# Four instruction orders of a decoder layer written anew, and one row turned in another PSUM bank

## The chip, the cores and the metric

The kernel runs on all 8 cores of one Trainium2 chip, in two dies of four cores. Every core runs the same program on its own share of the query rows; the cores don't exchange anything. The metric is the device time of the slowest core in microseconds: 127.73 us is the median of 3 runs before the change (127.01 to 128.74). Lower is better.

## The reference, cut to what matters

One sandwich layer on x of 1024 rows by 512: causal attention with 32 query heads and 8 key heads of width 16, then a gated feed-forward part with integer weights. The norms have no weights.

```python
def layernorm(x): return (x - mean(x)) / sqrt(var(x) + 1e-5)

h = layernorm(x)
q, k, v = h @ Wq.T, h @ Wk.T, h @ Wv.T          # 32 heads of 16; 8 heads of 16; 8 heads of 16
q, k = rope(q), rope(k)
attn = softmax(causal(q @ k.T / 4)) @ v         # each key head serves 4 query heads
x = x + layernorm(attn @ Wo.T)

h = layernorm(x)
gate = h @ (gate_wq * gate_scale[:, None]).T    # 1792 wide, integers from -128 to 127
up   = h @ (up_wq * up_scale[:, None]).T
y = (silu(gate) * up) @ (down_wq * down_scale[:, None]).T
out = x + layernorm(y)
```

## The kernel before, in words

Each core computes the keys and values of all 1024 rows, but the queries, the attention and the feed-forward part of its own 128 rows only (every eighth row of x). Products of fp32 numbers are made of a high and a low part: `hi` is the number rounded to fp32r, `lo` the rest, and a product is the sum of hi x hi, lo x hi and hi x lo.

No scheduler is at work. Each of the four engines PE, ACT, DVE and POOL runs through a list of steps (`PE_STEPS`, `ACT_STEPS`, `DVE_STEPS`, `POOL_STEPS`), strictly in the order of its list. Before a step an engine waits for the semaphores that the step needs; whatever stands behind a waiting step waits too. The function `schedule()` (line 84) writes the lists in a loop over nine row tiles and a loop over eight key heads. SP issues the loads of x, the attention weights and the scales in a fixed order.

**The projections.** `SEQ` names nine tiles of 128 rows: the key tiles 0 to 4, the core's own rows, and the key tiles 5 to 7. The steps below carry the tile's place s in this sequence (0 to 8; 5 is the core's own tile), or the key tile t (0 to 7).

- `LN`, `MEAN`, `VAR` (DVE): statistics of a tile of x. `LN` on POOL: the inverse root. `XN` (DVE): x minus its mean.
- `XT` (PE): x turned, four transposes. `XH` (ACT): high part of it, copied from PSUM. `XL` (DVE): low part.
- `PJ` (PE): 12 matmuls of the projection. `PO` (ACT): its result scaled and copied out (two instructions, v and k; for the own tile one, q_raw).
- `KR` (POOL): the rotation of the keys, four instructions. `KH` (ACT) and `KL` (DVE): high and low part of the rotated keys. `KT` (PE): keys turned. `KE` (ACT): turned keys copied out into `kT`.
- `QR`, `QL` (DVE), `QH` (ACT): the same for the two halves of the queries. `QT` (PE): 16 transposes of the queries into four banks. `QE` (ACT and DVE): copies of these into `qT`, by pair of heads.
- `WKV`, `WQ` (ACT, DVE, POOL): weights split into high and low parts.

**The scores.** `S.g.part` (PE) computes scores of key head g, and `S.g.part` on DVE adds the mask and takes the maximum over the keys; each head has three parts, and two PSUM slots take turns. `MP.g` (DVE) splits the maxima, `M.g` turns them (PE) and puts them into `qT` (ACT), `ST.g.b` computes the scores again, turned and less the maximum (PE), and their exponentials (ACT). `PV.u.b` is the product with v of four heads, `OC.u` copies it out, `B.u` turns it and divides it by the sums. `AX`, `WO`, `Y1`, `X2`, `XU` lead to the feed-forward part through the output projection, the residual and the second norm.

**The look at the weights.** The feed-forward weights are integers that the kernel takes as exact in fp32r. Whether that holds is looked up at run time: `LOOK.k` squares a piece of 128x1024 weights and keeps the largest square or their sum, on ACT nine pieces (line 677), on DVE twelve (line 812). `MOST` takes the largest of these by partition, PE turns the column (line 1097), `TURNED` takes its largest, `FLAG` compares, and PE, DVE and SP read the flag (`LARGE`) before they choose the fast or the slow feed-forward part. A look has to wait until its weights have landed:

```python
act.wait_ge(gu_loaded[a // (2 * HT * BANK)], 16)
```

Looks 0 to 2 on DVE and look 0 on ACT read group 0 of the gate and up weights; looks 1 to 4 on ACT read group 1. POOL issues the loads of the four groups as steps `GU.0` to `GU.3` (2048 KB each, the last 1024 KB), and that of the down weights as `DOWN` (3584 KB). `WO_SPLIT` (POOL) splits the output weights.

**`WARM.n.b`** is n matmuls of zeros into bank b, which keep TensorE's clock up. 

## Time and profile before

| | |
|---|---|
| median of 3 runs | 127.73 us (127.01 to 128.74) |
| the profiled execution, slowest core | 127.62 us |
| its span, first to last instruction (core 4) | 125.7 us |
| spans of the eight cores | 124.0 to 125.7 us |
| busy: PE, DVE, ACT, POOL | 84%, 75%, 55%, 33% |
| chain that ended last | PE 49%, DVE 27%, DMA 8%, no visible wait 6%, ACT 4% |
| loaded by one core | 17.62 MB, 142 GB/s over the span |

The 1.9 us between the span and the device time lie around the program. The page's 40 slices are 3.14 us each: the DMA engines are busy from slice 2 to slice 20, up to 63 us, and DVE and PE change places as the busier engine. On the profile's time axis the projections end near 41 us, the scores and the product with v near 86 us, the feed-forward part begins at 98.7 us and the last store ends at 125.7 us. Shares of busy time are averages over these stages; the sections below go by single rows.

### The profile page before, as it was taken

Reading aid. Unit: us, or ns where it says so; the run is one execution under the profiler, and the core shown is the slowest. Engines: PE = TensorE matmul, PEld = TensorE weight load, DVE = VectorE, ACT = ScalarE, POOL = GpSimd, SP = SyncE. Lnnn points to the kernel's source line nnn. Section 1 sums busy time; section 2 is a strip of 40 time slices with the busy share of each in tenths; the row PEclk is TensorE's granted clock in tenths of the full one; section 3 lists DMA queues with packets and bytes.
Section 4 is the critical chain, followed back from the end, with each engine's and each line's share of the span. In section 5 each row is a group of like instructions: output and inputs, shape, how many; then the busy total and the mean of one; then the engine's idle time right before and its main releaser. Section 6 shows DMA issues by size and latency. Waiting matters only on the chain.

```text
span 125.7 us, 2119 instructions; the slowest of 8 cores (124.0 to 125.7 us)
## 1 busy us (share of the span) xinstructions
...
## 2 busy tenths in 40 slices
...
GB/s 90 192 297 265 294 317 248 150 277 314 336 344 323 342 339 339 394 310 310 146 5 0 0 0 5 0 3 0 5 0 0 5 8 0 0 0 0 0 0 83
DMA packets 3900, 18.04 MB, mean 144 GB/s; under 512 B 688, under 2 KB 1456, under 8 KB 2992
## 3 DMA queue, kind: packets, MB, share of 16 engines
...
q8 instruction: 7, 0.11, 0.4%
...
HBM read 17.62 MB, written 0.26 MB: 142 GB/s over the span
## 4 chain that ended last, share of the span: by engine, by line
PE 49%; DVE 27%; DMA 8%; issue 6%; ACT 4%; SPq 2%; DVEq 0%; POOL 0%; ACTq 0%
PE bank L957 27%; PE score L957 15%; DMA x_sb<-x 8%; DVE score L795 8%; DVE stats L721 3%; PE score L973 3%; SPq L473 2%; DVE wq_lo L761 2%; DVE xn L752 2%; PE bank L1056 2%; PE bank L973 2%; DVE m_hl L801 2%; DVE looked_dve L812 2%; DVE xT_lo L779 2%; ACT k_st L643 1%
## 5 line engine op out<-in xcount | busy, mean ns | idle before, releaser
L524 POOL TENSOR_TENSOR rstd<-var_eps,expo 128x1 f32<-128x1 f32 x12 | 8.2, 680 | 67.0 <-DVE var_eps L729 66.9
L795 DVE CUSTOM_DVE_ANT_0 score<-score,mask_sb 128x512 f32<-128x512 f32 (+3 forms) x32 | 25.7, 847 | 2.0 <-PE score L957 1.9
L664 ACT ACTIVATE prob<-bank 128x512 f32<-128x512 f32 (+2 forms) x40 | 19.8, 558 | 5.3 <-PE bank L957 4.8
L957 PE MATMUL bank<-no_data 128*128 128x512 bf16 x42 | 13.8, 447 | 3.0 <-issue 1.6
L957 PE MATMUL score<-kT,qT 128*128 128x512 f32 (+1 forms) x48 | 15.3, 399 | 1.1 <-issue 0.8
L957 PE MATMUL bank<-qT,kT 128*128 128x512 f32 (+3 forms) x64 | 16.0, 339 | 0.2 <-ACT qT L656 0.2
L957 PEld LDWEIGHTS bank<-qT,kT 128*128 128x128 f32 x64 | 10.6, 191 | 3.2 <-ACT prob L664 1.5
L973 PE MATMUL bank<-ident_sb,xn 128*128 128x128 f32 x36 | 7.2, 333 | 5.2 <-DVE xn L752 3.2
L973 PEld LDWEIGHTS bank<-ident_sb,xn 128*128 128x128 f32 x36 | 4.8, 166 | 8.2 <-DVE xn L752 5.4
L957 PEld LDWEIGHTS score<-kT,qT 128*128 128x128 f32 x48 | 7.3, 190 | 3.9 <-issue 3.6
L677 ACT ACTIVATE looked<-w_gu_first 128x1024 bf16<-128x1024 f32 x9 | 9.5, 1057 | 0.2
L957 PE MATMUL bank<-prob,v_sb 128*32 128x448 f32 (+7 forms) x128 | 9.0, 410 | 0.0
L957 PEld LDWEIGHTS bank<-no_data 128*128 128x128 bf16 x45 | 4.1, 109 | 7.9 <-issue 5.4
L957 PE MATMUL bank<-late_sb 128*128 128x64 bf16 x64 | 8.8, 199 | 0.0
L721 DVE BATCH_NORM_STATS2 stats<-x_sb 128x6 f32<-128x512 f32 x8 | 5.5, 687 | 4.4 <-DMA x_sb<-x 4.4
L812 DVE CUSTOM_DVE_ANT_0 looked_dve<-w_down 128x1024 bf16<-128x1024 f32 x7 | 8.1, 1219 | 0.0
L618 ACT CAST xT_hi<-bank 128x512 fp32r<-128x512 f32 x9 | 5.3, 586 | 4.2 <-PE bank L973 4.2
L656 ACT CAST qT<-bank 2x512 fp32r<-2x512 f32 x8 | 4.6, 574 | 5.1 <-PE bank L1056 5.0
L779 DVE TENSOR_TENSOR xT_lo<-bank,xT_hi 128x512 fp32r<-128x512 f32 x9 | 6.2, 687 | 1.0 <-ACT xT_hi L618 1.0
L692 ACT ACTIVATE gate_sb<-gate_sb,rstd 128x512 f32<-128x512 f32 (+1 forms) x4 | 2.7, 670 | 7.3 <-DVE gate_sb L875 7.2
L957 PE MATMUL bank<-w_gu_first,x2T_hi 128*128 128x512 f32 x24 | 6.7, 399 | 0.0
L973 PE MATMUL bank<-ident_sb,k_st 128*128 128x128 f32 x32 | 5.0, 278 | 1.7 <-DVE k_st L775 1.7
...
## 6 DMA issues: line engine op xcount, KB each, us to landing
w_gu_first<-ffn_gu POOLq DMA_DIRECT2D x3, 2048.0 KB, 18.1
...
wq_raw<-w_q SPq DMA_DIRECT2D x1, 1024.0 KB, 10.3
...
```

What stands on the lines that cost most here:

```text
L524: nc.gpsimd.tensor_tensor(rstd[:, slot:slot + 1], var_eps[:, slot:slot + 1], expo[:], ALU.pow).then_inc(rstd_ready, 1)
L618: nc.scalar.copy(xT_hi[:, s % 2].rearrange("p k q -> p (k q)"), bank[TURNED[s % 2]][:]).then_inc(xhi_ready, 1)
L656: nc.scalar.copy(qT[first:first + 2, g], bank[SHIFTED[turn % 3]][0:2]).then_inc(shifted_read, 1)
L664: nc.scalar.activation(prob[:, g % CG, PROB_AT[b]:PROB_AT[b + 1]], bank[SHIFTED[turn % 3]][:, ST_FIRST[b]:ST_FIRST[b] + ST_WIDTH[b]], ACT. ...
L677: nc.scalar.activation(looked[:, 0:width], look_at(LOOKS[k]).bitcast(F32), ACT.Square, accum_out=squares[:, k:k + 1]).then_inc(look_ready, 1)
L692: nc.scalar.activation(gate_sb[:, n % 2, 0:width], gate_sb[:, n % 2, 0:width], ACT.Silu, scale=rstd[:, RES:RES + 1]).then_inc(silu_ready, 1)
L721: nc.vector.bn_stats(stats[:, slot], src).then_inc(stats_ready, 1)
L779: nc.vector.tensor_tensor(xT_lo[:, s % 2].rearrange("p k q -> p (k q)"), bank[TURNED[s % 2]][:], xT_hi[:, s % 2].rearrange("p k q -> p (k ...
L795: op = nc.vector.tensor_tensor_reduce(sc, sc, mask_sb[:, S - width:S], 1.0, -3 * BIG, ALU.add, ALU.max, rowmax[:, g, qb:qb + 1])
L812: nc.vector.tensor_tensor_reduce(looked_dve[:, k % 2], piece, piece, 1.0, 0.0, ALU.mult, ALU.max, squares[:, at:at + 1]).then_inc(dve_look ...
L957: return nc.tensor.matmul(o, l, r, start=start, stop=stop)
L973: op = nc.tensor.transpose(b[:, P * k:P * (k + 1)], source(k), ident_sb[:])
```

## The change

Every engine executes the same operations on the same data, apart from the matmuls of zeros: there were 9 + 2 ahead of the second transposes and 12 in the first part of the scores, and there are now 15 and 9; ahead of `WO` there are 4 in place of 3, and behind it 2 + 6 + 2 in place of 5 + 5. `schedule()` is gone; the four lists are written out. The column of `MOST` is now turned in bank 7 in place of bank 0, and PE waits ahead of it for the last exponential.

```diff
-def schedule():
-    pe, act, dve, pool = [], [], [], []
...
-PE_STEPS, ACT_STEPS, DVE_STEPS, POOL_STEPS = schedule()
+def steps(text):
+    def part(p):
+        return tuple(int(b) for b in p.split("+")) if "+" in p else int(p) if p.isdigit() else p
+    return [tuple(part(p) for p in word.split(".")) for word in text.split()]
...
+PE_STEPS = steps("""
+WARM.15.5 XT.0 XT.1 PJ.0 XT.2 PJ.1 XT.3 KT.0 PJ.2 XT.4 PJ.3 KT.1 XT.5 PJ.4 KT.2 XT.6 PJ.5 KT.3 XT.7 XT.8 PJ.6 KT.4
+PJ.7 PJ.8 KT.5 QT S.0.1 S.1.1 KT.6 KT.7 S.0.2 S.1.2 S.0.3 WARM.8.6 S.1.3 WARM.1.6 M.0 S.2.3 S.2.2 ST.0.0 ST.0.1
...
+ACT_STEPS = steps("""
+WKV XH.0 XH.1 WQ.0 WQ.1 PO.0 XH.2 KH.0 PO.1 WQ.2 WQ.3 XH.3 KH.1 KE.0 PO.2 PO.3 XH.4 KH.2 XH.5 KE.1 KE.2 XH.6 KH.3
+PO.4 LOOK.0 XH.7 PO.5 KH.4 PO.6 XH.8 KE.3 KE.4 KH.5 PO.7 PO.8 QH.0 QH.1 KH.6 QE.0.0 QE.2.0 KH.7 KE.5 QE.2.1 QE.3.0
...
+ST.7.1 ST.7.2 LOOK.5 ST.7.3 LOOK.6 ST.7.4 OC.1 LOOK.7 AX LOOK.8 XU SILU
...
+LOOK.5 LOOK.6 LOOK.7 LOOK.8 LOOK.9 LOOK.10 B.0 B.1 AX LOOK.11 MOST Y1_STATS TURNED FLAG Y1 X2_STATS X2 XU
...
+POOL_STEPS = steps("""
+LN.0 WKV.1 LN.1 LN.2 KR.0 LN.3 GU.0 KR.1 LN.4 KR.2 LN.5 KR.3 LN.6 LN.7 KR.4 LN.8 KR.5 GU.1 LATE GU.2 KR.6 KR.7 GU.3
...
                 elif kind == "TURNED":
                     dve.wait_ge(turned_ready, 1)
-                    nc.vector.tensor_reduce(most[:], bank[0][0:1, 0:P], AX_X, ALU.max).then_inc(most_all_ready, 1)
+                    nc.vector.tensor_reduce(most[:], bank[SHIFTED[2]][0:1, 0:P], AX_X, ALU.max).then_inc(most_all_ready, 1)
...
                 elif kind == "MOST":
                     pe.wait_ge(most_ready, 1)
-                    nc.tensor.transpose(bank[0][0:1, 0:P], w_most[:], ident_sb[:]).then_inc(turned_ready, 1)
+                    pe.wait_ge(shifted_read, len(SHIFTED_AT))
+                    nc.tensor.transpose(bank[SHIFTED[2]][0:1, 0:P], w_most[:], ident_sb[:]).then_inc(turned_ready, 1)
```

How the lists move instructions is seen at three places. The first is ACT in the second half of the projections. `k_raw` is the end of a `PO`, `kT` is `KE`, `k_st` is `KH`, `xT_hi` is `XH`, and `q_raw` is `PO.5`, the own tile. Before, from `PO.4` to `PO.6`:

```order
L632 ACTIVATE k_raw<-score,rstd 128x128 [waits krot_ready]
L637 CAST kT<-bank 128x4x128 [waits kt_done]
L643 CAST k_st<-k_rot 128x8x32 [waits kt_done,krot_ready]
L618 CAST xT_hi<-bank 128x512 [waits proj_done,xt_done]
L626 ACTIVATE q_raw<-score,rstd 128x512 [waits rstd_ready,proj_done]
L637 CAST kT<-bank 128x4x128 [waits kt_done]
L643 CAST k_st<-k_rot 128x8x32 [waits kt_done,krot_ready]
L618 CAST xT_hi<-bank 128x512 [waits proj_done,xt_done]
L629 ACTIVATE v_sb<-bank,rstd 128x8x16 [waits rstd_ready,proj_done]
```

Now, from `PO.4` to `XH.8`:

```order
L526 ACTIVATE k_raw<-score,rstd 128x128 [waits krot_ready]
L571 ACTIVATE looked,squares<-w_gu_first 128x1024 [waits gu_loaded0]
L512 CAST xT_hi<-bank 128x512 [waits proj_done,xt_done,look_ready]
L520 ACTIVATE q_raw<-score,rstd 128x512 [waits rstd_ready,proj_done]
L537 CAST k_st<-k_rot 128x8x32 [waits kt_done,krot_ready]
L523 ACTIVATE v_sb<-bank,rstd 128x8x16 [waits rstd_ready,proj_done]
L526 ACTIVATE k_raw<-bank,rstd 128x128 [waits krot_ready]
L512 CAST xT_hi<-bank 128x512 [waits proj_done,xt_done]
```

`LOOK.0` of ACT, which stood behind the last copy of the projections, stands between `PO.4` and `XH.7`, and waits for group 0 of the gate and up weights. `PO.5` went from ahead of `XH.7` to behind it, and `XH.6` (not in the second piece) from behind `PO.4` to ahead of it.

The second place is DVE. `LOOK.0` stood between parts 2 and 1 of the scores of head 2 (`ISA` is the custom instruction with its read of the result):

```order
L795 ISA score,rowmax<-score,mask_sb 128x768 [waits s_done]
L795 ISA rowmax 128x1
L812 ISA looked_dve,squares<-w_gu_first 128x1024 [waits gu_loaded0]
L812 ISA squares 128x1
L795 ISA score,rowmax<-score,mask_sb 128x512 [waits s_done]
```

It now stands behind `XL.7`, ahead of the low part of key tile 4 and of the rotation of the queries:

```order
L646 TENSOR_SCALAR xn<-x_sb,mv 128x512 [waits xt_done,mean_ready] x2
L673 TENSOR_TENSOR xT_lo<-bank,xT_hi 128x512 [waits xhi_ready] x2
L706 ISA looked_dve,squares<-w_gu_first 128x1024 [waits gu_loaded0]
L706 ISA squares 128x1
L669 TENSOR_TENSOR k_st<-k_rot,k_st 128x8x16 [waits khi_ready]
L673 TENSOR_TENSOR xT_lo<-bank,xT_hi 128x512 [waits xhi_ready]
L320 TENSOR_TENSOR q_cos<-q_raw,rope_q_sb 128x256 [waits rope_q_loaded,proj_read]
```

The third place is POOL. Before, the load of group 1 stood between the norm of tile 5 and the rotation of key tile 3:

```order
L524 TENSOR_TENSOR rstd<-var_eps,expo 128x1 [waits var_ready]
L531 DMA w_gu_first<-ffn_gu 128x4096 [waits rstd_ready]
L426 TENSOR_TENSOR k_cos<-k_raw,rope_k_sb 128x128 [waits khi_ready,klo_ready,krot_ready,proj_read]
```

Now it stands behind the rotation of key tile 5, which needs `PO.6` of ACT, with that of group 2 close behind it:

```order
L320 TENSOR_TENSOR k_cos<-k_raw,rope_k_sb 128x128 [waits khi_ready,klo_ready,krot_ready,proj_read]
L321 TENSOR_TENSOR k_sin<-k_raw,rope_k_sb 128x8x8
L322 TENSOR_TENSOR k_sin<-k_raw,rope_k_sb 128x8x8
L323 TENSOR_TENSOR k_rot<-k_cos,k_sin 128x128 [waits pool_done]
L425 DMA w_gu_first<-ffn_gu 128x4096
L447 CAST late_sb<-late_raw 128x192 [waits masks_loaded]
L425 DMA w_gu_first<-ffn_gu 128x4096
```

The load of group 0 keeps its place, behind the norm of tile 3 (`LN.3`).

## Rows read from the trace of the kernel before

**Rows 1.** Cores: us from first to last instruction, mean granted TensorE clock.
```profile
core 4: 125.7 us, clock 0.986
```

**Rows 2.** Chain that ended last, core 4: start us, us, what.
```profile
30.76 0.49 ACT xT_hi L618
```

**Rows 3.** Loads of groups 0 and 1, core 4: duration ns, start; then landing.
```profile
L531 POOL DMA_DIRECT2D w_gu_first<-ffn_gu x1: 791/791/791, 18.2 to 18.2; - x1
DMA to landing us min/median/max: 16.5/16.5/16.5
...
L531 POOL DMA_DIRECT2D w_gu_first<-ffn_gu x1: 622/622/622, 24.9 to 24.9; - x1
DMA to landing us min/median/max: 18.1/18.1/18.1
```

**Rows 4.** DMA queues, core 4, 18 to 31.4 us: packets, MB, share of 16 engines.
```profile
q0 software_dynamic: 133, 2.08, 51.0%
q1 hardware_dynamic: 505, 1.26, 49.2%
```

**Rows 5.** Timeline of ACT: start us, us, line, out<-in, [idle before <-releaser].
```profile
25.37 0.36 ACT L632 ACTIVATE k_raw<-score,rstd 128x128 f32<-128x128 f32 x1
...
29.29 0.69 ACT L626 ACTIVATE q_raw<-score,rstd 128x512 f32<-128x512 f32 x1 [1.16 <-PE score L957]
...
30.34 0.42 ACT L643 CAST k_st<-k_rot 128x256 fp32r<-128x256 f32 x1
30.65 0.60 ACT L618 CAST xT_hi<-bank 128x512 fp32r<-128x512 f32 x1
...
43.84 1.06 ACT L677 ACTIVATE looked<-w_gu_first 128x1024 bf16<-128x1024 f32 x1
...
45.02 1.06 ACT L677 ACTIVATE looked<-w_gu_first 128x1024 bf16<-128x1024 f32 x1
```

**Rows 6.** Timeline of PE, transposes of the queries.
```profile
37.56 1.04 PE L973 MATMUL bank<-ident_sb,q_st 128*128 128x128 f32 x8
38.43 1.04 PE L973 MATMUL score<-ident_sb,q_st 128*128 128x128 f32 x8
```

**Rows 7.** Timeline of PE, projections of tiles 0 and 2.
```profile
10.70 1.12 PE L973 MATMUL bank<-ident_sb,xn 128*128 128x128 f32 x4 [1.57 <-DVE xn L752]
...
12.04 0.41 PE L957 MATMUL score<-wkv_hi,xT_hi 128*128 128x256 f32 x1
12.26 0.41 PE L957 MATMUL score<-wkv_lo,xT_hi 128*128 128x256 f32 x1
...
18.26 0.28 PE L957 MATMUL score<-wkv_hi,xT_hi 128*128 128x256 f32 x1
18.38 0.28 PE L957 MATMUL score<-wkv_lo,xT_hi 128*128 128x256 f32 x1
```

**Rows 8.** Timeline of DVE, scores.
```profile
45.56 1.24 DVE L795 CUSTOM_DVE_ANT_0 score<-score,mask_sb 128x1024 f32<-128x1024 f32 x1
...
51.51 2.18 DVE L812 CUSTOM_DVE_ANT_0 looked_dve<-w_gu_first 128x1024 bf16<-128x1024 f32 x1
...
54.78 0.76 DVE L801 CAST m_hl<-rowmax 128x4 fp32r<-128x4 f32 x1
...
58.92 0.17 DVE L801 CAST m_hl<-rowmax 128x4 fp32r<-128x4 f32 x1
...
65.15 1.22 DVE L812 CUSTOM_DVE_ANT_0 looked_dve<-w_gu_first 128x1024 bf16<-128x1024 f32 x1
```

**Rows 9.** Timeline of PE from the last maxima on.
```profile
78.21 0.60 PE L1056 MATMUL bank<-ident_sb,m_hl 128*2 128x128 f32 x4 [0.50 <-DVE m_hl L803]
...
89.08 0.81 PE L957 MATMUL bank<-no_data 128*128 128x512 bf16 x3
89.91 0.50 PE L957 MATMUL score<-wo_hi,at_hi 128*128 128x512 f32 x1
...
97.22 0.38 PE L957 MATMUL bank<-no_data 128*128 128x512 bf16 x1 [1.61 <-issue]
97.44 0.60 PE L973 MATMUL score<-ident_sb,x2n 128*128 128x128 f32 x4
```

**Rows 10.** Timeline of DVE, the flag.
```profile
95.45 0.13 DVE L850 TENSOR_SCALAR large_w<-most 1x1 int32<-1x1 f32 x1
```

More of the change, by code:

```diff
@@ new lines @@
+""")
+ACT_STEPS = steps("""
+WKV XH.0 XH.1 WQ.0 WQ.1 PO.0 XH.2 KH.0 PO.1 WQ.2 WQ.3 XH.3 KH.1 KE.0 PO.2 PO.3 XH.4 KH.2 XH.5 KE.1 KE.2 XH.6 KH.3
+PO.4 LOOK.0 XH.7 PO.5 KH.4 PO.6 XH.8 KE.3 KE.4 KH.5 PO.7 PO.8 QH.0 QH.1 KH.6 QE.0.0 QE.2.0 KH.7 KE.5 QE.2.1 QE.3.0
+QE.1.0 KE.6 QE.1.1 KE.7 LOOK.1 LOOK.2 LOOK.3 M.0 ST.0.0 ST.0.1 ST.0.2 M.1 ST.0.3 ST.0.4 ST.1.0 ST.1.1 ST.1.2 M.2
+ST.1.3 ST.1.4 ST.2.0 ST.2.1 ST.2.2 M.3 ST.2.3 ST.2.4 ST.3.0 ST.3.1 LOOK.4 ST.3.2 M.4 ST.3.3 ST.3.4 ST.4.0 ST.4.1
+ST.4.2 OC.0 M.5 ST.4.3 ST.4.4 ST.5.0 ST.5.1 ST.5.2 M.6 ST.5.3 ST.5.4 ST.6.0 ST.6.1 ST.6.2 M.7 ST.6.3 ST.6.4 ST.7.0
```

144 lines of the change are left out of this document (17 added, 127 removed).

## The prediction, made before the changed kernel ran

> **What bounds the kernel now.** I read the cores first: the slowest spans 125.7 us [rows 1], and the profiled execution took 127.62 us, 0.1 us under the median of the three runs (127.73). All sums below are against 127.62. The chain of waits comes next. In the projections it runs through ACT's copy of the turned tile 7, `XH.7`, at 30.7 us [rows 2]; the timeline has its start at 30.65 [rows 5]. From there a line of short steps on all four engines leads to the scores. What the reader is to see there is that no engine is saturated between 30 and 41 us: it is latency from step to step, and whatever holds up `XH.7` holds up everything. In the first scores the chain stays on DVE, and from head 2 on PE is the bound up to the end of the product with v.
>
> The third view is the landing of the weights, since the change moves steps that wait for them. Group 0 of the gate and up weights is issued at 18.2 us and has landed 16.5 us later, at 34.7; group 1 is issued at 24.9 and lands at 43.0 [rows 3]. The DMA engines are full all that time with the loads of SP.
>
> **The change part by part.**
>
> *1. Two looks now wait for group 0.* In the kernel before ACT's `LOOK.0` ran at 43.84 [rows 5] and DVE's at 51.51 [rows 8], both long behind the landing. Now ACT's stands behind `PO.4`, whose second half began at 25.37 [rows 5]. Nothing that it waits for is later than before, so ACT is there by 26 to 28 us, and group 0 comes at 34.7. Its issue can't come much sooner: it stays behind `LN.3`. So ACT stands still for some 7 us, and `XH.7`, the copies of the queries, and all that follows stand behind it. The look itself takes 1.18 us from start to start (43.84 to 45.02 [rows 5]). `XH.7` then starts at 34.7 + 1.2 = 35.9, against 30.65: **+5.25 us**. Bounds: of the 2.10 MB of group 0, 2.08 MB had been moved on its queue by 31.4 us [rows 4]; the rest of the time went on the slowest of the 16 engines, and others had begun on group 1. If the absence of group 1 let the last bytes come with the rest, `XH.7` would start at 32.6 (+1.95). If the load of wo, which SP now issues earlier since it waits for the last `XN`, gets between them, 1 us more (+6.25). I take the measured landing, since the slow engine had its share of group 0 ahead of its share of group 1 before as well.
>
> The Trainium skill (DMA: Bandwidth & Descriptors, section Anatomy of one DMA — SWDGE (gpsimd) path) fits a load from POOL's queue as about 2.0 us plus its bytes over 436 GB/s, by which group 0 would take an estimated 6.8 us and land at 25.0 us. The rows give 16.5 us for the same load, as other loads are in flight.
>
> *2. From `XH.7` to the first scores.* I walk the new lists from T0 = 35.9 with durations from the rows; a copy of ACT repeats each 0.3 to 0.6 us (29.29, 30.34 and 30.65 in [rows 5]). ACT: `XH.7`, `PO.5`, `KH.4`, `PO.6`, `XH.8`, `KE.3` end at T0+2.95. DVE: `XL.7` to +1.15, `LOOK.0` (1.2 [rows 8]) to +2.35, `KL.4` to +2.55. PE: `KT.4` from +3.0 to +3.4, `PJ.7` and `PJ.8` at 12 matmuls of 0.12 us each (18.26 to 18.38 [rows 7]) to +6.2; `PO.8` to +6.75, `QH.0` and `QL.0` to +7.65, `QT` at 0.87 us for eight (37.56 to 38.43 [rows 6]) to +9.4. ACT's queue of copies ends `QE.3.0` at +11.8, `S.1.1` is there at +12.3, and DVE has done its first five score steps at +16.55. Before, the fifth ended at 46.87 (45.56 + 1.24 and the read [rows 8]), 16.2 after `XH.7`. **+0.35 us**, with 1 us to either side for my walk.
>
> *3. PE goes cold.* PE's last work ahead of the stall is `PJ.6` (the part of the list with `XT.8` in front of it), near 31 us, and its next is `KT.4` at T0+3.0 = 38.9, some eight us later. In this trace an idle time of 1.57 us among others was followed by a stretch at the lower of the two levels: 0.22 us from one matmul of 256 columns to the next (12.04 to 12.26), which is 1.2 GHz, against 0.12 later, 2.4 GHz [rows 7]; that stretch was 5.6 us long, from 10.70 to about 16.3. At the low level `KT.4`, `PJ.7` and `PJ.8` take up to 5.6 us in place of 3.1, so between 0 (the clock held) and +2.8. The delay of `KH.7`, which waits for POOL, hides half a microsecond. I take 1.3: **+1.3 us**.
>
> *4. Loads of groups 1 and 2 later.* `GU.1` now follows `KR.5`, which needs `PO.6`: T0+4.1 = 40.0 instead of 24.9. POOL loses nothing by that (three rotations come 0.6 us sooner, inside the stall). But the DMA engines run dry, and ACT's `LOOK.1` to `LOOK.3` wait for group 1. They can start at T0+14.4 = 50.3 at the earliest; group 1, issued at 40.0, would have to take over 10.3 us to hold them. Before it took 18.1 with the engines full, and 43.0 - 34.7 = 8.3 behind group 0. It takes the nearest, 8 to 11: no cost. At 18.1 it would land at 58.1, and the maxima of head 0 would wait for some 7 us; that end is left to what the range leaves out, since it needs full engines.
>
> *5. DVE's look leaves the scores.* It took 2.18 us at its old place (1.22 elsewhere [rows 8]), 2.04 on the chain, and PE waited for the scores behind it: **-2.0 us**; at least 1.15. POOL splits wo earlier relative to the scores, so that the copy of the maxima takes 0.17 in place of 0.76 [rows 8]: **-0.6 us**.
>
> *6. The saturated stretch.* From `M.2` on PE has the same matmuls to do. Its gaps there, 0.50 ahead of `M.7` [rows 9] and a few of 0.1, may go: **-0.4 us** (0 to -0.7). Looks 4 to 6 of ACT lie in the shadow of PE. What could be late there next is DVE with its looks 1 and 2 (1.2 each); it had waited for PE in that stretch before.
>
> *7. The tail.* `FLAG` comes a microsecond before its old 95.45 [rows 10]; PE, which started again at 97.22 and had the turned rows at 97.44 [rows 9], gains 0.35 at most, until x2n is late next. A fourth matmul of zeros (0.2) ahead of `WO` doesn't quite fit: three ended at 89.9, as `WO` began [rows 9]. Behind it the table load for SiLU is hidden by the first gate products. **-0.2 us**. The other bank costs nothing: no row reads bank 7 then. The 15 warm matmuls and everything before 26 us lie in the shadow of group 0.
>
> Sum: 5.25 + 0.35 + 1.3 - 2.0 - 0.6 - 0.4 - 0.2 = +3.7, **131.3 us**. The certain part is small; the result is one large wait less four small gains.
>
> **The rivals.**
>
> *A. The load is there in time (faster).* Group 0 lands by 28 us, so neither look waits. Then terms 1 and 3 vanish, and 127.62 + 0.35 - 3.2 = 124.8. For it: nothing else was asked of POOL's queue, and SP's loads of x are done by 20 us. Against: 2.08 MB had only just been moved by 31.4, on a queue that began behind 1.26 MB of SP's in the same stretch [rows 4]. The fit of the Trainium skill quoted above would make it so.
>
> *B. It lands early, with its mean byte (no difference).* `XH.7` at 32.6, clock held or not: 127.62 + 1.95 + 0.35 - 3.2 = 126.7, with term 3 at 128.0. For it: without group 1 behind it there is more rate for the slowest engine. This decides from a landing below 33 us.
>
> *C. The stall spreads (much slower).* PE stays at the low level into the scores, and the eight warm matmuls ahead of `S.1.3` take 3.4 us (0.43 each) in place of 1.7; or group 1 lands past 52 us and holds `M.0`. Each gives 1.7 to 2.7 more: 133.5 to 134. For it: PE has gaps of up to 2 us between `QT` and `S.0.2` in my walk.
>
> *D. The order does not bind*, since something else on the way to the first scores was late by 4 us anyway. The chain [rows 2] speaks against it; then the gains remain, near 126.
>
> **How the numbers follow.** Chances: the forecast 0.55 (its own range 129.3 to 133.2), A 0.09, B 0.18, C 0.12, D 0.06. The range that leaves out 2 in 10 runs from 126.4, the low end of B, to 134.5, the high end of C. 2% of 127.73 is 2.55 us, which is about what a measurement can tell from no change: faster is under 125.2, slower over 130.3. Slower: four fifths and more of the forecast and all of C, 0.60. Faster: A and a part of D, 0.11. The rest is 0.29.
>
> **What would show it.** A wait of ACT's square of `w_gu_first` for its load, 5 to 8 us long and ending at 33 to 36 us; `XH.7` 1.2 us behind it; a PE idle of over 5 us near 32 to 38, with 0.22 us per matmul of 256 columns after it; group 1 issued near 40; the first five score steps of DVE ending near 53.7; no look between parts 2 and 1 of head 2. If ACT's look starts before 29 us, the forecast is wrong at its first term. If it starts at 35 and the end still comes near 127, my walk overstates the way from `XH.7` to the scores.

## The result, and the profile after

The changed kernel takes 136.29 us (median of 4 runs, 134.90 to 136.70), the kernel before beside it 128.24 (127.01 to 130.19): ratio 1.063, 95% interval 1.055 to 1.070. The forecast was 131.3 us with a range of 126.4 to 134.5. Slower was right; +8.05 us was measured, against +3.7 forecast, and the result lies above the range. The steps that failed are the way from `XH.7` to the first maxima, the loss of PE's clock and the gain from DVE's look. An execution now and then falls into a second, slower state of the chip: the ratios in this document leave such executions out, the medians don't.

The profiled execution took 136.70 us, against 127.62 before. Its cores:

```profile
core 1: 131.9 us, clock 0.957
core 2: 134.8 us, clock 0.931
...
core 5: 129.2 us, clock 0.967
```

They are farther apart than before, and the reason is the first thing to read. The next lines are from ACT's timeline (start us, us, line, out<-in, idle before and what ended it), core 2 of the changed kernel, which answer to [rows 5]:

```profile
29.17 0.38 ACT L526 ACTIVATE k_raw<-score,rstd 128x128 f32<-128x128 f32 x1
34.74 1.06 ACT L571 ACTIVATE looked<-w_gu_first 128x1024 bf16<-128x1024 f32 x1 [5.19 <-DMA w_gu_first<-ffn_gu]
...
35.92 0.59 ACT L512 CAST xT_hi<-bank 128x512 fp32r<-128x512 f32 x1
```

ACT stands still for 5.19 us for group 0, and `XH.7`, the copy of the turned tile 7, starts at 35.92: the first term of the prediction, as it was worked out. On core 5 the same load was there at 31.6, and that core ended 5.6 us earlier. In this execution the slowest core is the one whose load came last.

From there to the maxima of head 0, PE's timeline on core 2:

```profile
39.02 1.09 PE L867 MATMUL bank<-ident_sb,k_st 128*128 128x128 f32 x4 [5.48 <-ACT kT L531]
...
40.55 0.41 PE L851 MATMUL score<-wkv_lo,xT_hi 128*128 128x256 f32 x1
40.76 0.41 PE L851 MATMUL score<-wkv_hi,xT_hi 128*128 128x256 f32 x1
...
46.88 1.06 PE L867 MATMUL bank<-ident_sb,q_st 128*128 128x128 f32 x8 [1.47 <-DVE q_st L665]
...
51.09 0.75 PE L851 MATMUL score<-kT,qT 128*128 128x512 f32 x2 [1.92 <-ACT qT L545]
51.64 1.91 PE L867 MATMUL bank<-ident_sb,k_st 128*128 128x128 f32 x8
...
58.42 0.60 PE L950 MATMUL bank<-ident_sb,m_hl 128*2 128x128 f32 x4
...
64.89 0.60 PE L950 MATMUL bank<-ident_sb,m_hl 128*2 128x128 f32 x4
...
87.54 0.60 PE L950 MATMUL bank<-ident_sb,m_hl 128*2 128x128 f32 x4 [0.32 <-DVE m_hl L697]
```

After the idle time of 5.48 us the matmuls of 256 columns come 0.21 us apart: 1.2 GHz. Near 45 us the level is back at 2.4 GHz, and then PE waits twice more, 1.47 and 1.92 us. The eight key transposes behind that take 1.91 us. On core 1 they took 1.03:

```profile
49.89 1.03 PE L867 MATMUL bank<-ident_sb,k_st 128*128 128x128 f32 x8
```

So there are two stretches at the low level on core 2. Its windows show both (us; then busy us and instructions of PE, PEld, DVE, ACT, POOL; granted clock; DMA share; GB/s):

```profile
39.00:44.20 5.20, 5.18 (x25) 5.20 (x26) 3.50 (x10) 1.51 (x4) 3.43 (x8) 0.50 0.29 101
...
50.50:54.50 4.00, 3.41 (x13) 2.95 (x14) 2.55 (x9) 2.70 (x6) 3.83 (x5) 0.61 1.02 279
```

Cores 0, 2 and 6 have the second stretch, and are the three slowest; the others don't. In the ledger, the page's core before (core 4) stands against the page's core after (core 2). `M.0` turns the maxima of head 0, `M.2` those of head 2, `M.7` the last. The last three lines of PE's timeline above are these three steps after the change, [rows 9] has `M.7` before, and these are `M.0` and `M.2` before (core 4):

```profile
47.74 0.60 PE L1056 MATMUL bank<-ident_sb,m_hl 128*2 128x128 f32 x4 [0.82 <-DVE m_hl L803]
...
55.88 0.60 PE L1056 MATMUL bank<-ident_sb,m_hl 128*2 128x128 f32 x4 [0.45 <-DVE m_hl L803]
```

| stretch | before | after | difference | forecast |
|---|---|---|---|---|
| to `XH.7` | 30.65 | 35.92 | +5.27 | +5.25 |
| `XH.7` to `M.0` | 17.09 | 22.50 | +5.41 | +1.65 |
| `M.0` to `M.2` | 8.14 | 6.47 | -1.67 | -2.6 |
| `M.2` to `M.7` | 22.33 | 22.65 | +0.32 | -0.4 |
| `M.7` to the end | 47.49 | 47.26 | -0.23 | -0.2 |
| span | 125.7 | 134.8 | +9.1 | +3.7 |

The forecast's +0.35 and +1.3 are in the second row, its -2.0 and -0.6 in the third: the copy of 0.76 us that was to take 0.17 [rows 8] is that of head 2. The fourth row is the same on all eight cores: 22.3 us before and 22.6 to 22.7 after. In the tail PE started again 0.9 us behind the end of its zeros, where it had waited 1.61 [rows 9], and the first gate product began 5.48 us behind the end of `WO` instead of 5.75.

### The profile page after: what moved, and what is told of

Same layout as the page of the kernel before. It is cut to its first block, busy times and chain, and to the rows that moved or that the text cites. A ratio compares the mean times of both kernels' runs of the same rounds, so it can differ in the third digit from the quotient of the medians.

```text
span 134.8 us, 2118 instructions; the slowest of 8 cores (129.2 to 134.8 us)
## 1 busy us (share of the span) xinstructions
PE 110.0 (82%) x707; PEld 81.5 (60%) x710; DVE 92.6 (69%) x215; ACT 68.5 (51%) x137; POOL 40.3 (30%) x74
## 4 chain that ended last, share of the span: by engine, by line
PE 49%; DMA 19%; issue 11%; DVE 9%; ACT 5%; POOL 2%; SPq 2%; DVEq 0%; ACTq 0%; POOLq 0%
PE bank L851 24%; PE score L851 17%; DMA w_gu_first<-ffn_gu 12%; DMA wq_raw<-w_q 8%; PE bank L867 3%; PE score L867 2%; PE bank L950 2%; SPq L367 2%; DVE stats L615 2%; DVE score L689 1%; DVE looked_dve L706 1%; POOL rstd L418 1%; ACT qT L545 1%; ACT kT L531 1%; DVE at_n L714 1%
## 5 line engine op out<-in xcount | busy, mean ns | idle before, releaser
L418 POOL TENSOR_TENSOR rstd<-var_eps,expo 128x1 f32<-128x1 f32 x12 | 7.3, 612 | 75.9 <-DVE var_eps L623 75.8
L867 PE MATMUL bank<-ident_sb,k_st 128*128 128x128 f32 x32 | 6.1, 330 | 6.2 <-ACT kT L531 6.1
L851 PEld LDWEIGHTS score<-kT,qT 128*128 128x128 f32 x48 | 7.9, 201 | 5.2 <-issue 3.7
L851 PEld LDWEIGHTS bank<-no_data 128*128 128x128 bf16 x47 | 5.0, 113 | 9.0 <-issue 5.5
L867 PEld LDWEIGHTS bank<-ident_sb,k_st 128*128 128x128 f32 x32 | 4.7, 171 | 7.0 <-DVE k_st L669 6.8
L867 PE MATMUL bank<-ident_sb,xn 128*128 128x128 f32 x36 | 6.3, 315 | 2.8 <-DVE xn L646 2.8
L851 PE MATMUL bank<-prob,v_sb 128*32 128x448 f32 (+7 forms) x128 | 8.5, 409 | 0.0
L320 POOL TENSOR_TENSOR k_cos<-k_raw,rope_k_sb 128x128 f32<-128x128 f32 x8 | 4.1, 508 | 11.4 <-ACT k_raw L526 8.5
## 6 DMA issues: line engine op xcount, KB each, us to landing
w_gu_first<-ffn_gu POOLq DMA_DIRECT2D x3, 2048.0 KB, 15.8
```

Source lines behind the costliest of these rows:

```text
L320: ops.tensor_tensor(c, r, tab(0, 0, HD), ALU.mult)
L418: nc.gpsimd.tensor_tensor(rstd[:, slot:slot + 1], var_eps[:, slot:slot + 1], expo[:], ALU.pow).then_inc(rstd_ready, 1)
L851: return nc.tensor.matmul(o, l, r, start=start, stop=stop)
L867: op = nc.tensor.transpose(b[:, P * k:P * (k + 1)], source(k), ident_sb[:])
```

## The experiments

A number that recurs is the **walk**: from the start of `XH.7` to the start of `M.0`. On the eight cores before it was 16.2 to 17.1 us; in the changed kernel 22.5 to 22.6 on the three cores with two low stretches, and 20.0 to 20.9 on the five with one. Ratios are to the kernel before, run beside it on the same chip; that of e12 is of the medians and has no interval, its four times (130.41 to 131.85) being too few for one. The looks late are both `LOOK.0` in their old places, behind the projections.

| run | us | ratio (95%) | walk by core, us |
|---|---|---|---|
| e1 looks late | 130.89 | 1.024 (1.018-1.030) | 19.3 on three, 20.7 on four, 22.0 |
| e2 24 zeros in the stall | 133.96 | 1.049 (1.046-1.053) | 18.6 to 22.9 |
| e3 old orders, looks early | 132.58 | 1.037 (1.030-1.044) | 18.3 to 20.0 |
| e4 loads 1, 2 early | 135.37 | 1.059 (1.052-1.065) | 20.7 to 22.6 |
| e5 looks late, 15 zeros | 129.83 | 1.015 (1.008-1.022) | 19.3 on all |
| e6 stall, 39 zeros | 137.01 | 1.069 (1.063-1.076) | 18.6 to 20.2 |
| e7 before, DVE's look late | 128.36 | 1.004 (1.001-1.007) | as before |
| e8 e5, old places of ACT | 129.82 | 1.015 (1.009-1.021) | 18.9 on six, 18.6, 20.1 |
| e9 stall, 30 zeros | 135.77 | 1.057 (1.052-1.062) | 18.6 on seven, 20.2 |
| e10 old walk, new rest | 127.88 | 1.002 (0.999-1.005) | as before |
| e11 e8, rotation ahead | 129.71 | 1.017 (1.012-1.023) | 18.5 on all |
| e12 load ahead | 130.98 | 1.027, see above | 18.6 on four, to 21.5 |
| e13 e11, fewer zeros | 129.38 | 1.013 (1.008-1.018) | 18.7 on all |
| e14 e10, load and look ahead | 129.34 | 1.009 (1.005-1.013) | 16.2 to 21.5 |
| e15 e12 and e13 together | 131.66 | 1.031 (1.027-1.036) | 19.8 on six, 19.0, 21.4 |
| e16 e1, 39 zeros | 138.83 | 1.087 (1.079-1.094) | 22.5 |
| e17 look in a wait, 8 ahead | 126.05 | 0.990 (0.987-0.992) | as before |
| e18 look in a wait, 7 ahead | 125.79 | 0.990 (0.986-0.993) | as before |

### Is it the two looks?

**e1: both looks back in their old places, everything else new.**

```diff
-PO.4 LOOK.0 XH.7            (ACT)
+PO.4 XH.7 ... KE.7 LOOK.0 LOOK.1
-XL.7 LOOK.0 KL.4            (DVE)
+XL.7 KL.4 ... S.2.2 LOOK.0 S.2.1
```

> The changed kernel with the two LOOK.0 back where they were: ACT's ahead of LOOK.1, DVE's between parts 2 and 1 of head 2. Everything else of the new orders stays. Theory S (stall and what it does to PE's clock): ACT copies tile 7 near 31 us instead of 35.9, PE doesn't stand still for over 2 us ahead of KT.4 and so stays at the full level, and M.0 follows XH.7 by 17 to 18 us instead of 22.5. Against 136.3 that takes away 5.3 + 4 to 5 and gives back 1.5 for DVE's look between scores: 127.5 to 129. Rival W (the new order of the short steps is itself longer): only the 5.3 go, M.0 comes 21 to 22 us after XH.7, and the time is 131.5 to 133.

130.89 us, between the two theories. The time falls by some 5 us, most of the loss. But the kernel is still 2.4% slower than before without the stall of 5 us for the load, and the walk is 19.3 at best and 20.7 to 22.0 on five cores. These had a stretch at the low level, though ACT had not stood still for the load. Two pieces from core 4, PE's timeline and the window:

```profile
44.83 0.59 PE L851 MATMUL score<-kT,qT 128*128 128x512 f32 x2 [1.92 <-ACT qT L545]
...
49.14 3.64 PE L851 MATMUL bank<-no_data 128*128 128x512 bf16 x8
```

```profile
47.20:53.00 5.80, 5.71 (x14) 2.76 (x14) 4.43 (x8) 4.99 (x9) 4.42 (x5) 0.51 1.00 274
```

Here the eight zeros ahead of `S.1.3` do take 3.64 us, as rival C of the prediction had it. On the other four of the five cores PE was at the low level for some 3 us, between 43.8 and 48.5. So neither theory holds alone: the new order costs time by itself, and it loses the clock by itself.

**e3: the reverse, the old orders with the two looks alone moved early.**

```diff
+ACT: LOOK.0 ahead of XH.7;  DVE: LOOK.0 ahead of KL.4
```

> The kernel before with the two LOOK.0 alone moved early: ACT's ahead of XH.7, DVE's ahead of KL.4. The old orders stay otherwise. Theory S: the stall and the low level that follows it come in the old order too: +5.3, +3 to 4, and -1.5 for the look taken out of the scores, 134 to 136.5. Rival W: +5.3 and -1.5 alone, 131.5 to 132.5. DVE's look is two steps earlier than in the changed kernel (ahead of KL.4, where XL.7 still follows), which may cost up to 1 more in either.

132.58, between them too: `XH.7` came at 33.4 to 34.6 us, where it had come at 29.9 to 31.3, and the walk went from 16.2-17.1 to 18.3 and more. The two looks alone cost 3.7% with the old order around them. Core 0, with `XH.7` at 34.51 and a walk of 20.0, was at 132.0 us of span where core 1 was at 127.9.

**e12: both looks stay early, and the load is issued 5 us sooner.**

```diff
-LN.2 KR.0 LN.3 GU.0 KR.1    (POOL)
+LN.2 GU.0 KR.0 LN.3 KR.1
```

> The changed kernel with the load of group 0 issued ahead of KR.0 on POOL, where POOL stood idle for 2.7 us: near 13.7 us instead of 18.9. Both looks stay early. Theory D1 (the landing is the issue plus 15 to 16 us): LOOK.0 starts at 29.3 to 30, just behind PO.4, the stall and both stretches at the low level are mostly gone, 129.5 to 131. Rival D2 (the engines are full until 34 us whatever is issued when): the landing stays at 33 to 35 and the time at 136, or the loads of x and w_q come later by a microsecond, and it is slower still.

One step moved on POOL takes the ratio from 1.063 to some 1.03 and gives back 4 to 5 of the 8 us. On core 3 the issue and ACT's look:

```profile
13.45 0.79 POOL L425 DMA_DIRECT2D w_gu_first<-ffn_gu  x1 [0.32 <-POOL rstd L418]
```

```profile
29.63 1.06 ACT L571 ACTIVATE looked<-w_gu_first 128x1024 bf16<-128x1024 f32 x1 [2.00 <-DMA w_gu_first<-ffn_gu]
```

16.2 us from issue to landing, as before (16.5, [rows 3]) and after (15.8): the transfer takes as long as ever, and what counts is its start. Theory D1 holds in this, and in the time. On the eight cores the looks of ACT start at 28.2 to 31.3, not all within the expected 29.3 to 30, and three cores still have a stretch at the low level. On cores 0, 1, 3 and 7 the walk is 18.6, at the full level and with no zeros in any gap. The fit of the Trainium skill (DMA: Bandwidth & Descriptors, section Anatomy of one DMA — SWDGE (gpsimd) path) that the prediction quoted had an estimated 6.8 us for such a load; the measurement decides. A load of the same size came much nearer to it where the DMA engines were almost idle at its issue: group 1 of the changed kernel, issued at 36.9 to 40.0, was there 7.6 to 10.7 us later.

**e4: groups 1 and 2 issued early again.**

```diff
-LN.5 KR.3 LN.6 LN.7 KR.4 LN.8 KR.5 GU.1 LATE GU.2
+LN.5 GU.1 KR.3 LN.6 LN.7 KR.4 GU.2 LN.8 KR.5 LATE
```

> The changed kernel with groups 1 and 2 issued as early on POOL as in the kernel before (behind LN.5 and KR.4). Theory S: group 0 still lands at 34 to 35, looks 1 to 3 of ACT were over 1.2 us before M.0 anyway, and the time stays within 1 us of 136.3. Rival L (DMA engines that ran dry, and groups 1 and 2 that landed late, held the scores): faster by 1.5 or more, with M.0 earlier and no change up to XH.7. If group 1 takes rate from group 0 instead, the landing moves to 35 to 36 and the time is up to 1 us longer.

135.37, within 1 us: the empty stretch of the DMA engines in the changed kernel cost nothing that was measured.

### The clock

**e2: zeros in the stall.**

```diff
-XT.8 PJ.6 KT.4              (PE)
+XT.8 PJ.6 WARM.24.0 KT.4
```

> The changed kernel with 24 matmuls of zeros into a free bank (some 5.1 us at 0.213 each) between PJ.6 and KT.4, where PE stood still for 5.5 us. The stall for group 0 stays. Theory S: the granted clock stays 1.0 from 34 us on, PJ.7 and PJ.8 take 3.1 us instead of 5.1, the second stretch at the low level (51 to 54 us on three cores) goes as well, and the time falls by 2.5 to 4.5: 132 to 134. Rival W: PE's clock was hidden by waits for other engines, and the time stays within 1 us of 136.3.

133.96: 1.7 (by the ratios) to 2.3 us under the changed kernel, so a part of the stall's price is the clock behind it, and less of it than the 2.5 to 4.5 us that theory S expected. On cores 1, 3 and 6 the walk is 18.6 to 18.7. On core 5 the load came at 31.29, before the zeros were through, and on cores 0, 4, 5 and 7 the later low stretch remained: the walks there are 20.8 to 22.9. Filling one gap was not enough.

**e5: e1 with zeros in the two later gaps.**

```diff
-KT.5 QT S.0.1 S.1.1 KT.6
+KT.5 WARM.7.5 QT S.0.1 WARM.8.5 S.1.1 KT.6
```

> The kernel with both LOOK.0 late, plus matmuls of zeros where PE stood still for 1.6 us ahead of QT (seven) and for 1.9 us ahead of S.1.1 (eight), into a free bank. In the run without them (130.9 us) half of the cores fell to the low level near 47 us and had M.0 20.7 to 22.0 us behind the copy of tile 7, the others 18.3 to 19.3. Theory C (this clock loss comes from those two gaps): every core has M.0 at 18.3 to 19.5 behind, the granted clock is 1.0 from 40 us on, and the time is 128.5 to 129.5. Rival O (only the order counts, the clock hides behind DVE): 130.5 to 131.5, the cores as far apart as before.

129.83 (the medians of e1 and e5 are 1.1 us apart, their ratios 0.9%, and the intervals just overlap). The trace is clearer than the times. The walk is 19.32 to 19.34 on all eight cores, and the clock is 1.0 in every window from 40 to 56 us. Theory C holds: the low stretch of e1 came with those two gaps. A core that has it is 1.4 to 2.7 us later at `M.0`.

**e6 and e9: the stall kept, zeros in all three gaps** (24, 7 and 8; then 20, 4 and 6). The first one's edit:

```diff
-XT.8 PJ.6 KT.4 PJ.7 PJ.8 KT.5 QT S.0.1 S.1.1 KT.6
+XT.8 PJ.6 WARM.24.0 KT.4 PJ.7 PJ.8 KT.5 WARM.7.5 QT S.0.1 WARM.8.5 S.1.1 KT.6
```

> The changed kernel, its stall for group 0 left in, with zeros both in the stall (24) and in the two later gaps (7 and 8). Theory C: no core is at the low level between 34 and 60 us, M.0 follows the copy of tile 7 by 18.3 to 19.5 us on every core (22.5 in the changed kernel's profile, up to 22.9 with the 24 alone), and the time is 131.5 to 133: what is left over the kernel before is the stall and the order. Rival O: 133.5 to 134.5, as with the 24 alone.

> The changed kernel with its stall, and zeros at the same three places as in the run with 24, 7 and 8 of them, now 20, 4 and 6. That run had M.0 where theory C put it (18.6 to 20.2 us behind tile 7) and lost some 4 us far behind it: PE started again 4.8 to 5.1 us after FLAG, against 1.4 to 1.5 in every other run, with no engine that it waited for. Theory F (that gap comes from where the instructions of PE lie, as 39 were added): with 30 added it is gone, or changes, and without it the time is 132 to 133.5. Rival K (keeping the clock through the scores brings the gap): it stays near 4 us, and the time is 136 to 137.

The walks came close to what theory C says (one core in either run still had a low stretch, and a walk of 20.2 us); in e9 it is 18.56 to 18.59 on seven cores with the stall left in. But both times were bad, for a reason far behind. In e6 on core 3, `FLAG` ended at 99.87 and PE did this:

```profile
98.76 1.89 PE L851 MATMUL bank<-no_data 128*128 128x512 bf16 x8
104.62 1.03 PE L851 MATMUL bank<-no_data 128*128 128x512 bf16 x2 [3.97 <-issue]
```

No engine ends that wait. It costs twice, since PE's clock falls with it (core 3, granted clock 0.57):

```profile
103.50:107.50 4.00, 2.88 (x10) 1.75 (x11) 0.34 (x1) 0.94 (x2) 1.04 (x1) 0.57 0.01 4
```

In e9 the gap behind `FLAG` was as in the changed kernel again (0.54 to 0.78), and one of 1.1 to 1.7 us stood a few matmuls farther on, among the transposes of x2n. Theory F expected it gone or changed, and it changed; but its 132 to 133.5 us missed, with 135.77 measured. Here too the clock is a part of it: core 1, which stayed at 1.00 from 103.5 to 107.5 us, took 48.5 us from `M.7` to its end, and the others, at 0.50 to 0.78 there, 49.9 to 51.5.

**e16: the same 39 zeros as in e6, without the stall** (the edits of e1 and of e6 together).

> The kernel with both looks late and the same 39 zeros as in the run that lost 4 us behind FLAG (24 ahead of KT.4, 7 ahead of QT, 8 ahead of S.1.1). Without the stall the 24 cost some 4 us of their own ahead of KT.4. Theory F (the gap lies at a place of PE's stream of instructions): PE starts again 4.5 to 5.1 us after FLAG, as there, against 1.4 to 1.6 elsewhere. Rival K (it comes from the stall, or from the state of the loads): 1.4 to 1.6.

PE started again 4.4 to 5.0 us behind the end of `FLAG` on all eight cores (gaps of 3.6 to 4.2 us), though nothing had stalled: rival K falls, and theory F stands. The gap goes with the number of matmuls that precede it. In e6 one packet of the instruction queue ran in it, between 101.5 and 102 us:

```profile
q8 instruction: 1, 0.02, 15.7%
```

The Trainium skill (Runtime: NRT & Kernel Launch, section Terms) has an engine's instruction memory refilled in blocks of 16 KiB, which is the size of this packet. That PE waited for such a block is likely, but no run here shows it: PE started 2.7 us behind the packet, and in e5 the same packet ran some 2 us behind `FLAG`, after PE had restarted.

### What is wrong with the new walk

**e8: ACT's `KE.3` and `QH.0` in their old places, on e5.**

```diff
-XH.7 PO.5 KH.4 PO.6 XH.8 KE.3 KE.4 KH.5 PO.7 PO.8 QH.0 QH.1
+XH.7 PO.5 KE.3 KH.4 PO.6 XH.8 KE.4 KH.5 PO.7 QH.0 PO.8 QH.1
```

> The kernel with both LOOK.0 late and the zeros ahead of QT and S.1.1, and ACT's copies KE.3 and QH.0 back in the places of the kernel before (KE.3 right behind PO.5, QH.0 ahead of PO.8). Theory A (the 2 us by which M.0 stands further behind tile 7 than before, 19.3 against 17.1, are ACT's copies: PE waits 1.8 us for KE.3 ahead of KT.4, and QL waits for QH.0 behind PO.8): M.0 at 17.5 to 18.2, the time 1 to 1.7 below the run without this edit. Rival P (PE's order, or POOL and DVE, keep it): under 0.5 us.

**e11: DVE's rotation of the queries ahead as well.**

```diff
-XL.7 KL.4 XL.8 QR.0 KL.5 QR.1 QL.0      (DVE)
+XL.7 KL.4 QR.0 XL.8 QR.1 KL.5 QL.0
```

> The run with ACT's copies KE.3 and QH.0 back in their old places (129.8 us; M.0 18.9 behind tile 7), with DVE's rotation of the queries moved too: QR.0 ahead of XL.8, and QR.1 ahead of KL.5. In the profiles DVE stood still for 1.2 us ahead of XL.8, with the queries' raw product there since 32.6, and the rotation ended 2.2 us later than in the kernel before. Theory Q (the order's cost is the rotation behind XL.8): QT starts 7.3 to 7.8 us behind tile 7 instead of 8.7, M.0 17.2 to 17.8 behind, the time 1 to 1.5 lower, 128.3 to 128.8. Rival P (PE's order keeps QT late): within 0.5 of 129.8.

**e13: e11 with three zeros ahead of `QT` instead of seven.**

> As the run with the queries' rotation ahead (129.7 us), with three zeros ahead of QT instead of seven. There QL had ended both halves at 38.2 on core 0 and PE was in its zeros until 38.9. Theory Q (the order's cost was the rotation and its copies): QT starts 7.3 to 7.6 us behind the copy of tile 7, M.0 17.5 to 17.9 behind (18.5 with seven, 19.3 in the new order as it is, 16.2 to 17.1 in the kernel before), and the time is 0.5 to 1 lower, 128.7 to 129.2. Rival P: M.0 stays at 18.3 or more, another engine holds it.

The walk went from 19.3 to 18.9 to 18.5, the times stayed: 129.83, 129.82, 129.71. So theory A of e8 and theory Q of e11 missed in the time and in most of the walk, and rival P had the time right in both. In e11 the queries were ready at 38.2 and PE was in its zeros until 38.9: what kept the clock now held the path. With three of them `QT` starts 7.4 us behind `XH.7`, as theory Q had it (9.1 in e5, 6.3 to 6.9 before), and DVE begins `MP.0` 17.1 us behind `XH.7` instead of 18.7. But `M.0` comes 1.6 us behind that instead of 0.65, so the walk stays over 18.3, as rival P had it: another engine holds it. The clock is 1.0 there; two timelines of core 0 show what holds it, DVE's and POOL's:

```profile
49.14 0.17 DVE L695 CAST m_hl<-rowmax 128x4 fp32r<-128x4 f32 x1
49.34 1.26 DVE L697 TENSOR_TENSOR m_hl<-rowmax,m_hl 128x4 fp32r<-128x4 f32 x1
```

```profile
49.31 1.27 POOL L480 TENSOR_TENSOR wo_lo<-wo_raw,wo_hi 128x512 fp32r<-128x512 f32 x1
```

A subtraction of four columns takes 1.26 us instead of 0.16 and ends with POOL's, at 50.6. It is a new wait in the place of the old one: the last `WO_SPLIT` of POOL. The Trainium skill (SBUF — State Buffer, section SBUF: two separate sides) has DVE and GpSimd (POOL) share a pair of ports as an exclusive lock: of a DVE operation with two inputs in SBUF and a GpSimd operation that reads SBUF, the one that starts first holds the pair for its whole length, and the other is blocked. The trace agrees: DVE's subtraction starts 0.03 us behind POOL's and ends 0.02 us behind it. The same shows in e1 on the cores with the low stretch (the copy took 0.92 to 1.10 us, ending with POOL's, instead of 0.30), and in [rows 8], where the look took 2.18 us instead of 1.22 and a copy 0.76 instead of 0.17 while POOL split wo:

```profile
54.24 1.28 POOL L586 TENSOR_TENSOR wo_lo<-wo_raw,wo_hi 128x512 fp32r<-128x512 f32 x1
```

The copy there starts at 54.78 and ends at 55.54, POOL's operation at 55.52. So the walk was too long for the reasons of e8, e11 and e13, and what these gave went to the zeros first and to POOL's port next. 129.38 is the end of this line, 1.3% above the kernel before: against its page's core the slowest core of e13 has `XH.7` 1.4 us later and a walk 1.65 longer, and gets 1.5 back behind `M.0`. Why `XH.7` is later there was not tried.

**e15: the load ahead, the looks early, the repaired walk.**

> The changed kernel with both looks early, repaired at the three places that the runs named: group 0's load issued ahead of KR.0; KE.3, QH.0 and QR.0 back ahead of PO.6, PO.8 and XL.8; zeros ahead of QT (three) and S.1.1 (eight). Theory (the miss is stall, clock and rotation, and nothing else): M.0 at 47.5 to 50 by core, no second stretch at the low level, 127.5 to 129. Rival (something else in the new order costs): it stays at 130 or more, though the load came in time.

131.66, no better than e12 alone, and the expectation failed: the load came in time, and what the rival said, that something else costs, holds. I had put DVE's look from ahead of `KL.4` to behind it. On core 1 DVE then stood still for 0.68 us ahead of `KL.4` and was busy from there to the end of the rotation, and PE waited 1.73 us for `KL.5` ahead of `KT.5`: a walk of 19.8, where e12 had 18.6. That the look's place is the cause is argued from this; no run moves it back.

### What DVE's look is worth

**e7: the kernel before, DVE's `LOOK.0` from between `S.2.2` and `S.2.1` to behind `MP.3`.**

> The kernel before with one edit: DVE's LOOK.0 goes from between parts 2 and 1 of head 2 to behind MP.3, where DVE waits 1 to 1.4 us for PE. This is the fifth term of the prediction by itself (-2.0). Theory G (the gain is real): M.2 comes 1.5 us earlier relative to M.1 and the time is 1.3 to 2.0 lower than before, 125.5 to 126. Rival H (it is given back before M.7, as PE is the bound from there on): M.2 is early, M.4 or M.5 is not, and the time is within 0.5 of before.

128.36 against 128.13, 0.1 to 0.7% slower: rival H. `M.2` to `M.7` took 23.46 to 23.48 us on all cores instead of 22.3: one look (1.15) more. `M.0` to `M.2` took 7.5 us in the mean of the cores instead of 7.85, since the copy of head 2's maxima now fell into POOL's splits (up to 1.28 us). What little was saved early was more than given back to the same engine.

**e10: old lists to `M.0`, new lists behind it.**

> All four engines' lists of the kernel before up to M.0 and MP.1, and those of the changed kernel from there on, with the other bank for the flag's row; DVE's LOOK.0 behind MP.3. Ledger of the two profiles: from M.0 to M.7 took 30.1 to 30.8 us before and 29.1 after, the part behind M.7 0.3 less. Theory G2 (the new lists are better from M.0 on): 1 to 1.5 us under the kernel before, 126.5 to 127. Rival H2 (PE is the bound there and the 1.0 came only from the lateness of M.0): within 0.5 of before.

127.88 against 127.52, `M.0` to `M.7` 30.1 to 30.7 (29.8 to 30.5 before). Theory G2 falls: with the look left inside it, the new part is no better than the old. From `M.2` on it is worse: with three looks behind `M.2` it takes 23.8 us on every core here and 23.5 in e7, and with two 22.65 in the changed kernel and 22.3 before. So the new order costs 0.33 us there. DVE's idle times in there (0.9 and 1.2 us in the changed kernel) had looked like room for a look, and aren't.

**e14: e10 with the load ahead and the look in the projections, ahead of `KL.4`.**

> The lists of the kernel before up to M.0 and those of the changed one from there on, with group 0's load issued ahead of KR.0 and DVE's LOOK.0 in the projections, ahead of KL.4; ACT's LOOK.0 stays late. Theory D1 with G (the look is worth its own length to DVE wherever it stands from MP.0 to MP.7): M.0 to M.7 takes 29.1 us instead of 30.1 to 30.7, group 0 lands at 28 to 31 and DVE waits for it under 1 us ahead of tile 7's low half, and the time is 0.5 to 1.2 under the kernel before. Rival S2 (DVE's wait for the load holds XL.7, and the slowest core decides): 0.5 to 2 above it.

Both sides came true. `M.0` to `M.7` fell to 29.0-30.0, and cores 1, 2, 3 and 6 ended at 123.1 to 124.0 us; but on core 7 DVE waited for the load, `XH.8` came at 37.94 instead of 33.7, and that core ended at 129.7. The slowest decides: 129.34.

**e17 and e18: the look into a wait of DVE's own.** On top of e10, all twelve looks move up by one place, so that none stays between `S.2.2` and `S.2.1` and one comes between `B.1` and `AX`, where DVE had waited 1.37 us for ACT before; eight looks or seven ahead of `B.0`. The edit of e18, against e10:

```diff
-MP.3 LOOK.0 LOOK.1 ... MP.7 LOOK.3 ... LOOK.10 B.0 B.1 AX LOOK.11
+MP.3 LOOK.0        ... MP.7 LOOK.2 ... LOOK.8  B.0 B.1 LOOK.9 AX LOOK.10 LOOK.11
```

> The old lists up to M.0 and the new ones from there, with DVE's twelve looks moved up by one: LOOK.0 and LOOK.1 at the places of LOOK.1 and LOOK.2, eight behind MP.7, one in the 1.4 us in which DVE waits between B.1 and AX, one behind AX. No look waits for a load. Theory G: a look costs its length between MP.0 and MP.7 and nothing in the wait ahead of AX, so M.0 to M.7 takes 29.1 to 29.5 us (30.1 before, 30.2 to 30.7 with the look behind MP.3), and the time is 0.8 to 1.3 under the kernel before. Rival: the look behind B.1 ends late and holds the low half of the attention's product, or PE binds, and it is within 0.4 of before.

> The same with seven looks behind MP.7 and two behind AX, as in the kernel before, so that B.0 isn't held by the eighth. Theory: B.1 follows its transposes at once (0.35 earlier), and MOST is ready 0.1 before Y1_STATS: 0.2 to 0.4 lower than the run with eight, 1.0 to 1.6 under the kernel before. Rival: FLAG comes later and PE starts later behind it, 0 to 0.5 higher.

126.05 and 125.79 against 127.36: 1% faster than the kernel before, and faster than the changed kernel by far. The timeline of DVE in e18, core 2:

```profile
86.28 0.42 DVE L714 TENSOR_TENSOR at_n<-score,inv_sum 128x256 f32<-128x256 f32 x1
86.62 1.22 DVE L706 CUSTOM_DVE_ANT_0 looked_dve<-w_down 128x1024 bf16<-128x1024 f32 x1
88.12 0.69 DVE L718 TENSOR_TENSOR at_lo<-score,at_hi 128x512 fp32r<-128x512 f32 x1 [0.28 <-ACT at_hi L576]
```

The look fits into the wait, 0.28 us of which is left. `M.0` to `M.7` takes 29.0 to 29.5 us on all cores, against 30.1 to 30.7 in e10. Theory G holds. Whether seven or eight looks come first makes no difference in the ratios; in the traces, `M.7` to the end is 0.3 to 0.4 us shorter with seven.

## Why the prediction was wrong, by its own steps

1. **Stall for group 0, +5.25:** right, +5.27, to its place and its end. ACT came at 29.5 and not at 26 to 28, which changed nothing. e1 and e12 confirm the cause. What I missed is the spread: the load lands anywhere between 31.6 and 34.7 on the cores of one execution, and the slowest core is the unlucky one. For rival B and rival A to win, all eight would have had to be early.
2. **The walk, +0.35: this step failed.** Stalled but with the clock held (e9), the walk is 18.56 us, and it is 18.57 in e12 without any zeros; 17.09 + 0.35 = 17.44 was forecast. The step was 1.1 us too small. My list had `QT` start at +7.65; it starts at +8.38 (e9, core 0), as `PO.8` ends at +7.3 instead of +6.75 and the high and low parts of the queries take 0.2 longer behind it. `S.1.1` is ready on DVE at +13.2 instead of +12.3, and the fifth score step ends at +17.9 instead of +16.55; 0.2 come back, as `M.0` follows it closer than before. The starting point was sound: `QT` stood 6.9 us behind `XH.7` on seven cores before and 6.3 on the eighth.
3. **PE at the low level, +1.3: mis-sized, and counted once where it comes twice.** On core 2 `QT` starts 10.96 us behind `XH.7`, against 8.38 in e9: the first stretch cost 2.6 us, twice the forecast. Behind `QT`, core 2 takes 1.35 us more than e9. That is the second stretch, behind the gaps of 1.5 and 1.9 us, with 0.35 of it in the first copy of the maxima, which took 0.66 instead of 0.30, in POOL's split. The prediction had a loss of the clock in the scores only as rival C, at 12 in 100; e5, e6 and e9 show that zeros in the two gaps hold the clock.
4. **Later loads, no cost:** right (e4), and group 1 landed 10.7 us after its issue, at 50.7.
5. **DVE's look leaves the scores, -2.0 and -0.6: this step failed.** `M.0` to `M.2` gave 1.67 us on the page's cores, and the look itself little of that. e1 is the changed kernel with the looks late: it has this look in its old place, at its plain 1.22 us, and takes 6.5 to 7.0 us there, against 6.4 to 6.6 without. So the look was worth 0.5 us at most in the new order. The rest is the new order itself. Likely it is POOL's splits, which lie elsewhere now: before, they held the look (2.18 us instead of 1.22) and the copies of heads 1 and 2 (0.50 and 0.76 instead of 0.17), and none is held behind `M.0` after. The 0.76 did become 0.17, as forecast. I added up durations of DVE as if all of them lay on the path. Behind `M.2` it is otherwise: there a look more costs its full 1.15 us (e7, e10), and one less gives it back (e17).
6. **Gaps in the saturated stretch, -0.4: this step failed.** `M.2` to `M.7` got 0.33 us longer on every core. PE isn't the bound that I had called it, as a look more on DVE lengthens the stretch by its own length: PE and DVE bind in turn. What in the new order costs the 0.33 was not taken apart.
7. **The tail, -0.2:** right, -0.23.

The errors add up to the miss: 1.1 (walk) + 1.3 (first stretch) + 1.35 (second) + 0.9 (`M.0` to `M.2`) + 0.7 (`M.2` to `M.7`) = 5.4 us, which is 9.1 - 3.7. Of the 5.4, some 2.3 to 2.6 is the clock. All of them went one way: each gain was taken in full, and each loss was taken small or once.

Of the rivals, A, B and D fell. No core had its load before 31.6 us, and the order did bind. B's condition, a landing below 33 us, was met on core 5, and that core had `XH.7` at 32.78, near B's 32.6. It still ended at 129.2 us of span, some 3 us later than B's 128.0 us of time allows, by steps 2, 3 and 5. C (the stall spreads) came true in part: the scores did lose the clock on three cores, but after it had come back, and the eight zeros ahead of `S.1.3` ran at the full level there (they took 3.64 us only on core 4 of e1). It was priced too low, since it stood on a forecast whose own terms were too small; and its 1.7 to 2.7 us on 131.3 are 133.0 to 134.0, not 133.5 to 134.
